# The last chunk's first half of quantised rows goes through DRAM and is transposed by DMA instead of by TensorE, in a kernel that fuses a selective scan layer and a ternary feed-forward layer

## Chip, cores and metric

The kernel runs on the 8 cores of one Trainium2 chip, one sequence of 2048 rows per core, with no traffic between the cores. The metric is the device time of the slowest core in microseconds. A change of under about 2% isn't told from none by the verdicts on this kernel.

## The reference

Each of the 8 sequences x (2048 rows of 1024) goes through two residual layers:

```
x = x + attn(layernorm(x))     # selective scan over time, 2048 channels, 16 states each
x = x + ffn(layernorm(x))

ffn(x): gate = silu(bitlinear(x, w_gate)); up = bitlinear(x, w_up)
        return bitlinear(gate * up, w_down)                # inner size 4096
bitlinear(x, w): einsum(act_quant(x), weight_quant(w))
act_quant(x):    s = 127 / clip(max(abs(x), -1), 1e-5); round(x * s) / s
```

weight_quant gives -1, 0 or 1 times a mean. What the change touches is act_quant ahead of w_down: gate * up of a row is scaled by the row's maximum, rounded to integers and multiplied by the ternary w_down.

## The kernel before

The 2048 rows of a core go in four chunks (p or ch, 0 to 3) of 512 rows. A chunk has 4 groups of 128 rows (b, 0 to 3); half h holds the groups 2h and 2h+1. Work is laid out by hand in slots of time: the scan takes slots 0 to END, 256 per chunk, with one step of 128 channels by 512 rows each on VectorE, and all other work of a chunk (input products, output product o, feed-forward g, u, d) is spread over the slots of the next. The last chunk's o, g, u and d can only come after the scan, in slots from END on; `last_parts` (L140) writes their order. A planner turns the wished slots into TensorE's order, one part a slot, with a PSUM bank of the least recently freed for each, and derives from it when each part's result is evicted, and by whom. Every other engine's list, SyncE's DMA queue included, is sorted by slot (`put`), and each engine runs its own list in order.

The parts after the scan are: `g` and `u` (gate and up, L1641), each 8 matmuls of 128x512 for one group of rows and 512 of the 4096 inner columns; `d` (down, L1667), 8 parts of 8 matmuls for one half and 512 output columns; `iqt` and `q2t` (L1605, L1612), transposes by TensorE: 4 matmuls of 128x128 against the identity into a bank, copied out by VectorE (L1378) or ScalarE (L1167).

The product gate * up lies in `gu`, rows on partitions. Once a half has its 32 g and u parts, VectorE computes the scale and quantises each group in two passes (`quantise`, L1434 and L1437) in place. The down product needs these rows with the inner index on partitions. In chunks 0 to 2 this is done through DRAM, all on SyncE's queue: `q2_store` (L914) writes a group, 1 MB in pieces of 256 bytes, to `q2_s`, and two `q2_turn` (L922) per half, in the following called turns, load half of it each, 1 MB, transposed into `q2F`. They wait until both groups are stored, and the first d part of a half waits for both. `q2F` shares its memory with `gu`. In chunk 3 TensorE does it: 16 `q2t` units per half, each 4 blocks of 128x128, into `xs`, which the scan no longer needs. Half 0's units stand between g and u parts 48 and 49 of 64, half 1's between the two halves' d parts.

Weights come from DRAM through a ring of five buffers `wF`, 512 KB each, by `w_load` (L822) on the same queue of SyncE. A load waits until the tile that lies five back has been used, and a queue item behind it waits as well. After the scan a tile serves two parts, so two groups of 8 matmuls.

Of the kernel before, what the change touches and what calls it, by code (L numbers as in the profile page):

```python
# [18 lines left out]
CH, NCH = 512, 4  # L19
# [29 lines left out]
def d_parts(p, h):  # L49
    return [(("d", p, h, d), s) for d in range(2) for s in range(8)]  # L50
# [84 lines left out]
def q2t_parts(h):  # L135

    return [(("q2t", 2 * h + j, q), 0) for q in range(8) for j in range(2)]


def last_parts():  # L140
    p = NCH - 1
    o = o_parts(p, 0)
    out = [(END + 4 + i, q) for i, q in enumerate(o[4:7])]
    out += [(END + 8, o[3]), (END + 9, o[7])]
    out += [(END + 11 + i, q) for i, q in enumerate(o_parts(p, 1))]
    out += [(END + 27 + i, q) for i, q in enumerate(iqt_parts(0) + iqt_parts(1))]
    gu = gu_parts(p, 0) + gu_parts(p, 1)
    out += [(END + 32 + i, q) for i, q in enumerate(gu[:16])]
    out += [(END + 48 + i, q) for i, q in enumerate(iqt_parts(2) + iqt_parts(3))]
    out += [(END + 52 + i, q) for i, q in enumerate(gu[16:48])]  # L150
    out += [(END + 84 + i, q) for i, q in enumerate(q2t_parts(0))]
    out += [(END + 100 + i, q) for i, q in enumerate(gu[48:])]
    out += [(END + 116 + i, q) for i, q in enumerate(d_parts(p, 0))]
    out += [(END + 138 + i, q) for i, q in enumerate(q2t_parts(1))]
    out += [(END + 154 + i, q) for i, q in enumerate(d_parts(p, 1))]
    return out


# [154 lines left out]
for _p in range(NCH):  # L313
    _t1 = EVICT["u", _p, 7, 1][1]
    _t2 = EVICT["u", _p, 7, 3][1]
    for _h, _t in ((0, _t1), (1, max(_t2, _t1 + 4))):
        put("dve", _t + 2, "qscale", _p, _h)
        put("dve", EVICT["d", _p, _h, 0][1] - 1, "beta", _p, _h)
        for i in range(2):
            put("dve", _t + 4 + 2 * i, "q2a", _p, 2 * _h + i)  # L320
            put("dve", _t + 5 + 2 * i, "q2", _p, 2 * _h + i)
            if _p < NCH - 1:
                put("sp", _t + 7 + 2 * i, "q2store", _p, 2 * _h + i)
        if _p < NCH - 1:
            put("sp", _t + 13, "q2turn", _p, _h, 0)
            put("sp", _t + 13, "q2turn", _p, _h, 1)


XT = []
# [215 lines left out]
def build_program():  # L545
# [973 lines left out]
    def tensor_program(te):  # L1519
# [34 lines left out]
        def part(key, s):  # L1554
# [12 lines left out]
            elif kind in "xz":  # L1567
                _, ch, c = key
                if kind == "x" and ch < 2:
                    if ch == 0:  # L1570
                        te.wait_ge(s_cast[CAST["x", c // 2]], 16)
                    wt = blk(wx0, c, 1024)
                else:
                    wt = weights(key, s)
                if kind == "x" and c == 0:
                    if ch < 2:
                        te.wait_ge(s_actev, ACT_ORD["tr", 4 * ch + 3, 1])
                    else:
                        te.wait_ge(s_xnF, 16 * (ch - 1))
                src = xqF if ch == 0 else xnF  # L1580
                if kind == "z" and ch == 2 and SLOT[key, s] < SL + N:
                    te.wait_ge(s_xnG, 16)
                    src = xnG
                for k in range(DC):
                    m = te.matmul(b0[:, :], blk(wt, k, 128), blk(src, k),  # L1585
                                  start=(k == 0), stop=(k == DC - 1))
            elif kind == "tr":
                _, tg, h = key
                te.wait_ge(s_ln1, tg + 1)
                for d in range(4):  # L1590
                    at = tg % 2 * D + (4 * h + d) * 128
                    m = te.matmul(b0[:, d * 128:d * 128 + 128], nb[:, at:at + 128],
                                  ident[:, :], start=True, stop=True)
            elif kind == "wt":
                te.wait_ge(s_w, key[1] * EC + key[2] + 1)
                for b in range(4):
                    m = te.matmul(b0[:, b * 128:b * 128 + 128], blk(wv, b, 128),
                                  ident[:, :], start=True, stop=True)
            elif kind == "iqt":
                _, b, q = key  # L1600
                n = NBUSE["ln2d", 4 * (NCH - 1) + b]
                te.wait_ge(s_ln2, 4 * (NCH - 1) + b + 1)
                for d in range(4):
                    at = n % 2 * D + (4 * q + d) * 128
                    m = te.matmul(b0[:, d * 128:d * 128 + 128], nb[:, at:at + 128],  # L1605
                                  ident[:, :], start=True, stop=True)
            elif kind == "q2t":
                _, b, q = key
                te.wait_ge(s_q2, 4 * (NCH - 1) + b + 1)
                for k in range(4):  # L1610
                    at = b * II + (4 * q + k) * 128
                    m = te.matmul(b0[:, k * 128:k * 128 + 128], gu[:, at:at + 128],  # L1612
                                  ident[:, :], start=True, stop=True)
            elif kind == "bc":
                ch = key[1]
                if s == 0:
                    te.wait_ge(s_wbc, 16)
                    te.wait_ge(s_actev, ACT_ORD["x", ch, EC - 1])
                for k in range(8 * s, 8 * s + 8):
                    m = te.matmul(b0[0:32, :], blk(wbc, k, 32),  # L1620
                                  blk(xs, ch % 2 * EC + k),
                                  start=(k == 0), stop=(k == EC - 1))
            elif kind == "bt":
                te.wait_ge(s_actev, ACT_ORD["bc", key[1]])
                for b in range(4):
                    m = te.matmul(b0[:, b * 32:b * 32 + 32], blk(BCsb, b, 128),
                                  ident[0:32, 0:32], start=True, stop=True)
            elif kind == "ms":
                te.wait_ge(s_asum, key[1] + 1)
                m = te.matmul(b0[:, 0:1], ones[:, :], asum[:, :], start=True, stop=True)  # L1630
            elif kind in "gu":
                _, p, ic, b = key
                wt = weights(key, s).bitcast(FP8)
                if kind == "g" and ic == 0 and b % 2 == 0:
                    if p == NCH - 1:
                        te.wait_ge(s_actev, ACT_ORD["iqt", b + 1, 1])
                    else:
                        te.wait_ge(s_xqF, 16 * (2 * p + b // 2 + 1))
                for k in range(DC):
                    at = b // 2 * 2048 + k * 256 + b % 2 * 128  # L1640
                    m = te.matmul(b0[:, :], xqF[:, at:at + 128], blk(wt, k),  # L1641
                                  start=(k == 0), stop=(k == DC - 1))
            elif kind == "o":
                _, p, h, d = key
                wt = weights(key, s)
                if p == NCH - 1 and s == 3:
                    te.wait_ge(s_yb, NCH * EC)
                elif h == 0 and d == 0 and s == 0:
                    te.wait_ge(s_ybr, 64 * p + (64 if p < NCH - 1 else 48))
                for k in range(4):  # L1650
                    for j in range(2):
                        at = (4 * s + k) * CH + (2 * h + j) * 128
                        m = te.matmul(ps[BANK[key][j]][:, :], ybr[:, at:at + 128],  # L1653
                                      blk(wt, k), start=(s == 0 and k == 0),
                                      stop=(s == 3 and k == 3))
            else:
                _, p, h, d = key
                wt = weights(key, s).bitcast(FP8)
                q2 = xs if p == NCH - 1 else q2F
                if p == NCH - 1 and d == 0:  # L1660
                    te.wait_ge(*turned(h, s))
                elif d == 0 and s == 0:
                    te.wait_ge(s_q2F[h], 32 * (p + 1))
                for k in range(4):
                    for j in range(2):
                        at = h * 8192 + (4 * s + k) * 256 + j * 128
                        m = te.matmul(ps[BANK[key][j]][:, :], q2[:, at:at + 128],  # L1667
                                      blk(wt, s % 2 * 4 + k),
                                      start=(s == 0 and k == 0),
                                      stop=(s == 7 and k == 3))  # L1670
# [84 lines left out]
```

## Time and profile before

| | us |
|---|---|
| median of 3 runs | 2307.01 |
| lowest, highest run | 2302.16, 2402.81 |
| the profiled execution | 2303.65 |
| its span on the slowest core (4) | 2301.9 |
| span of the other cores | 2274.7 to 2300.8 |

The profile is of one execution. Its span runs from the first instruction to the last on the slowest core; the execution's time holds a little more. Times in the rows are microseconds from the span's start. The scan ends at about 2077 us of it, and the part on which the change bears is the tail behind it. SPq is SyncE's DMA queue: the duration of a row there is how long the queue was held by issuing, and the time to landing runs from the issue to the data's arrival.

### The profile page before, as it was taken

To read this page: it belongs to the slowest core of one execution; us is meant where nothing else is said; L and a number is where in the kernel's file an instruction comes from. 1 tells how busy PE (TensorE), PEld (TensorE's weight loads), DVE (VectorE), ACT (ScalarE), POOL (GpSimd) and SP (SyncE) were. 2 spreads that over 40 slices of the span, in tenths; PEclk is the share of its full clock that TensorE was granted. 3 is DMA by queue.
4 is the path that set the end of the run, shared out by engine and by line. 5 is a ranking of instruction groups with operands and counts; after the bars stand their busy time and mean duration, and the time that the engine had idled before them with its cause. 6 is when DMAs were issued, how large, how long until landed. Compare 5 with 4: busy or idle time off the path is not lost.

```text
span 2301.9 us, 34693 instructions; the slowest of 8 cores (2274.7 to 2301.9 us)
## 1 busy us (share of the span) xinstructions
PE 1858.5 (81%) x9115; PEld 899.7 (39%) x9270; DVE 1831.8 (80%) x1984; ACT 1519.0 (66%) x2529; POOL 1401.2 (61%) x1207
## 2 busy tenths in 40 slices
PE   6795666676578787778898998988978988986998
PEld 3342333332234343334444444444433444443444
DVE  2776877799798688899878999889889898885451
ACT  3677988787577887686456787884446767442640
POOL 1576777786666566467776677667766677781000
PEclk9797788787699899899999999999989999998999
DMA  9859999987899665967855537364665373755443
GB/s 170 211 120 239 221 253 219 248 221 205 284 297 276 187 208 180 259 217 170 262 188 186 156 110 188 124 166 140 207 203 144 110 192 102 195 189 167 153 137 122
DMA packets 295709, 438.91 MB, mean 191 GB/s; under 512 B 160992, under 2 KB 201312, under 8 KB 295520
## 3 DMA queue, kind: packets, MB, share of 16 engines
q1 hardware_dynamic: 288464, 415.58, 60.7%
q0 software_dynamic: 7056, 21.11, 6.3%
q8 instruction: 83, 1.36, 0.2%
q14 instruction: 106, 0.87, 0.1%
HBM read 374.23 MB, written 80.35 MB: 197 GB/s over the span
## 4 chain that ended last, share of the span: by engine, by line
PE 41%; DVE 20%; issue 10%; DMA 10%; ACT 9%; SPq 5%; DVEq 4%; POOL 1%; ACTq 0%; POOLq 0%
DVE H_t L1481 11%; PE ps L1641 10%; PE ps L1667 6%; PE ps L1585 5%; PE u_ps L1693 4%; PE y_ps L1678 4%; PE ps L1565 3%; ACT a_t L1121 3%; DMA xt<-x 3%; PE ps L1653 2%; PE u_ps L1641 2%; DMA pf<-w_u 2%; SPq L958 1%; PE u_ps L1667 1%; SPq L922 1%
## 5 line engine op out<-in xcount | busy, mean ns | idle before, releaser
L1077 POOL TENSOR_TENSOR hc<-H_t,Cb 128x512 bf16<-128x512 f32 x1024 | 1224.0, 1207 | 616.9 <-DVE H_t L1481 609.3
L1481 DVE TENSOR_TENSOR_SCAN H_t<-a_t,h_state,u_ps 128x512 f32<-128x512 f32 x1024 | 1253.8, 1264 | 104.1 <-PE u_ps L1693 77.5
L1121 ACT ACTIVATE a_t<-dtb,A_all 128x512 f32<-128x512 bf16 x1024 | 680.0, 713 | 165.3 <-DVE H_t L1481 164.9
L1693 PE MATMUL u_ps<-diag,wT 128*128 128x256 bf16 x2048 | 332.6, 288 | 209.6 <-DVE H_t L1481 205.8
L1641 PE MATMUL ps<-wF,xqF 128*128 128x512 fp8e4 x1736 | 423.2, 391 | 57.8 <-ACT gu L1196 47.1
L1678 PE MATMUL y_ps<-hc,ident 128*128 128x512 bf16 x934 | 304.6, 402 | 82.5 <-POOL hc L1077 68.6
L1693 PEld LDWEIGHTS u_ps<-diag,wT 128*128 128x128 bf16 x2048 | 199.9, 102 | 394.3 <-issue 296.2
L1641 PEld LDWEIGHTS ps<-wF,xqF 128*128 128x128 bf16 x1736 | 170.3, 100 | 256.2 <-issue 89.8
L1565 PE MATMUL ps<-xs,wF 128*128 128x512 bf16 x1003 | 250.6, 393 | 4.9 <-ACT szev L1190 2.5
L1115 ACT COPY h_state<-H_t 128x2 f32<-128x2 f32 x384 | 71.8, 187 | 220.8 <-DVE H_t L1481 219.1
L1667 PE MATMUL ps<-wF,q2F 128*128 128x512 fp8e4 x768 | 181.7, 384 | 2.5 <-ACT wT L1173 1.5
L1678 PEld LDWEIGHTS y_ps<-hc,ident 128*128 128x128 bf16 x1024 | 95.9, 101 | 193.9 <-issue 113.8
L1585 PE MATMUL ps<-xnF,wI 128*128 128x512 bf16 x552 | 142.6, 403 | 19.4 <-ACT szev L1190 13.4
L1565 PEld LDWEIGHTS ps<-xs,wF 128*128 128x128 bf16 x1024 | 103.2, 101 | 113.8 <-issue 18.8
L1385 DVE SCALAR_TENSOR_TENSOR gu<-ps,suam,gu 128x512 bf16<-128x512 f32 x112 | 82.9, 740 | 79.6 <-PE ps L1641 74.5
L1267 ACT ACT_TABLE_LOAD x97 | 124.5, 1283 | 1.7
L1263 ACT ACT_TABLE_LOAD x97 | 124.5, 1283 | 1.5
L1653 PE MATMUL ps<-wF,ybr 128*128 128x512 bf16 x418 | 107.8, 397 | 7.1 <-ACT xs L1151 2.6
L1667 PEld LDWEIGHTS ps<-wF,q2F 128*128 128x128 bf16 x768 | 75.8, 99 | 81.8 <-issue 7.1
L1224 ACT ACTIVATE pf<-pf 128x1024 f32<-128x1024 f32 x96 | 100.2, 1044 | 5.5 <-DMA pf<-w_u 5.4
L1131 ACT ACTIVATE spt<-ps,bcap 128x512 f32<-128x512 f32 x64 | 43.4, 678 | 78.1 <-PE ps L1565 76.0
L1585 PEld LDWEIGHTS ps<-xnF,wI 128*128 128x128 bf16 x568 | 57.7, 103 | 83.1 <-issue 33.8
(149 smaller groups left out, 1789.5 us busy)
## 6 DMA issues: line engine op xcount, KB each, us to landing
wF<-wq_s SPq DMA_DIRECT2D x192, 512.0 KB, 3.9
pf<-w_g SPq DMA_DIRECT2D x64, 512.0 KB, 9.2
pf<-w_u SPq DMA_DIRECT2D x64, 512.0 KB, 9.9
wF<-wout_s SPq DMA_DIRECT2D x64, 512.0 KB, 5.1
wF<-wdt_s SPq DMA_DIRECT2D x62, 512.0 KB, 5.8
pf<-w_d SPq DMA_DIRECT2D x44, 512.0 KB, 5.5
wI<-win_s SPq DMA_DIRECT2D x72, 256.0 KB, 5.5
xt<-x SPq DMA_DIRECT2D x28, 512.0 KB, 7.5
```

What stands on the lines that cost most here:

```text
L1077: gp.tensor_tensor(blk(hc, t % RC), blk(H_t, t % RH), blk(Cb, t % N), ALU.mult).then_inc(s_hc, 1)
L1121: sc.activation(blk(a_t, tau % RA), blk(dtb, k % 3), ACTF.Exp, scale=A_all[:, tau % SL:tau % SL + 1]).then_inc(s_exp, 1)
L1263: sc.preload_act_table_set("silu_and_others")
L1267: sc.preload_act_table_set("natural_log_exp_and_others")
L1481: ve.tensor_tensor_scan(blk(H_t, tau % RH), blk(a_t, tau % RA), u_tile(tau), h_state[:, at:at + 1], ALU.mult, ALU.add).then_inc(s_scan, 1)
L1565: m = te.matmul(b0[:, :], blk(wt, k, 128), blk(xs, ch % 2 * EC + k), start=(k == 0), stop=(k == EC - 1))
L1585: m = te.matmul(b0[:, :], blk(wt, k, 128), blk(src, k), start=(k == 0), stop=(k == DC - 1))
L1641: m = te.matmul(b0[:, :], xqF[:, at:at + 128], blk(wt, k), start=(k == 0), stop=(k == DC - 1))
L1653: m = te.matmul(ps[BANK[key][j]][:, :], ybr[:, at:at + 128], blk(wt, k), start=(s == 0 and k == 0), stop=(s == 3 and k == 3))
L1667: m = te.matmul(ps[BANK[key][j]][:, :], q2[:, at:at + 128], blk(wt, s % 2 * 4 + k), start=(s == 0 and k == 0), stop=(s == 7 and k == 3))
L1678: m = te.matmul(y_ps[:, :], ident[:, :], blk(hc, tau % RC), start=(tau % N == 0), stop=(tau % N == N - 1))
L1693: m = te.matmul(u_ps[:, at:at + 256], blk(wT[k % 3], b, 128), diag[:, dg:dg + 256], start=True, stop=True)
```

## The change

Half 0 of chunk 3 is now treated as in the other chunks. `last_parts` no longer has its 16 transposes by TensorE, and everything behind them moves up by 16 slots. Two stores are put on SyncE's queue, one per group, 4 slots apart, and two turns, 6 slots apart. The d parts of this half read `q2F` and wait for both turns. Half 1 of the chunk is left as it is. The first `put` of the diff stands in a loop over i (0 and 1); `_t` is the slot in which the last u part of the half has been evicted.

```diff
--- before.py
+++ after.py
@@ -147,12 +147,10 @@
     gu = gu_parts(p, 0) + gu_parts(p, 1)
     out += [(END + 32 + i, q) for i, q in enumerate(gu[:16])]
     out += [(END + 48 + i, q) for i, q in enumerate(iqt_parts(2) + iqt_parts(3))]
-    out += [(END + 52 + i, q) for i, q in enumerate(gu[16:48])]
-    out += [(END + 84 + i, q) for i, q in enumerate(q2t_parts(0))]
-    out += [(END + 100 + i, q) for i, q in enumerate(gu[48:])]
-    out += [(END + 116 + i, q) for i, q in enumerate(d_parts(p, 0))]
-    out += [(END + 138 + i, q) for i, q in enumerate(q2t_parts(1))]
-    out += [(END + 154 + i, q) for i, q in enumerate(d_parts(p, 1))]
+    out += [(END + 52 + i, q) for i, q in enumerate(gu[16:])]
+    out += [(END + 100 + i, q) for i, q in enumerate(d_parts(p, 0))]
+    out += [(END + 122 + i, q) for i, q in enumerate(q2t_parts(1))]
+    out += [(END + 138 + i, q) for i, q in enumerate(d_parts(p, 1))]
     return out
 
 
@@ -321,9 +319,14 @@
             put("dve", _t + 5 + 2 * i, "q2", _p, 2 * _h + i)
             if _p < NCH - 1:
                 put("sp", _t + 7 + 2 * i, "q2store", _p, 2 * _h + i)
+            elif _h == 0:
+                put("sp", _t + 8 + 4 * i, "q2store", _p, i)
         if _p < NCH - 1:
             put("sp", _t + 13, "q2turn", _p, _h, 0)
             put("sp", _t + 13, "q2turn", _p, _h, 1)
+        elif _h == 0:
+            put("sp", _t + 20, "q2turn", _p, 0, 0)
+            put("sp", _t + 26, "q2turn", _p, 0, 1)
 
 
 XT = []
@@ -1656,8 +1659,8 @@
             else:
                 _, p, h, d = key
                 wt = weights(key, s).bitcast(FP8)
-                q2 = xs if p == NCH - 1 else q2F
-                if p == NCH - 1 and d == 0:
+                q2 = xs if (p, h) == (NCH - 1, 1) else q2F
+                if (p, h) == (NCH - 1, 1) and d == 0:
                     te.wait_ge(*turned(h, s))
                 elif d == 0 and s == 0:
                     te.wait_ge(s_q2F[h], 32 * (p + 1))
```

TensorE's list (PE) around the removed units, before. ps0 to ps2, y_ps and u_ps are PSUM banks; L1641 is g and u, L1612 the transposes; the number behind x counts matmuls. The list is shown from the second transpose unit on; ahead of the first one, which goes to ps2, stands a u part into ps0.

```order
L1612 MATMUL u_ps<-ident,gu 128x128 x4
L1612 MATMUL ps1<-ident,gu 128x128 x4
L1612 MATMUL u_ps<-ident,gu 128x128 x12
L1612 MATMUL ps2<-ident,gu 128x128 x4
L1612 MATMUL y_ps<-ident,gu 128x128 x4
L1612 MATMUL ps0<-ident,gu 128x128 x4
L1612 MATMUL u_ps<-ident,gu 128x128 x4
L1612 MATMUL ps1<-ident,gu 128x128 x4
L1612 MATMUL u_ps<-ident,gu 128x128 x12
L1612 MATMUL ps2<-ident,gu 128x128 x4
L1612 MATMUL y_ps<-ident,gu 128x128 x4
L1641 MATMUL ps0<-wF,xqF 128x512 x8
```

The same place after the change, where L1644 is g and u:

```order
L1644 MATMUL ps0<-wF,xqF 128x512 x8
L1644 MATMUL ps2<-wF,xqF 128x512 x8
L1644 MATMUL u_ps<-wF,xqF 128x512 x8
L1644 MATMUL ps1<-wF,xqF 128x512 x8
L1644 MATMUL u_ps<-wF,xqF 128x512 x24
L1644 MATMUL y_ps<-wF,xqF 128x512 x8
L1644 MATMUL ps0<-wF,xqF 128x512 x8
```

Nothing stands any longer between the part into ps0 and the next, which goes to ps2 in place of ps0.

VectorE's list (DVE) at the same place, before: L1385 multiplies up into gate, L1405 takes maxima, L1378 copies transposes out.

```order
L1385 SCALAR_TENSOR_TENSOR gu<-y_ps,suam,gu 128x512
L1378 CAST xs<-ps2 128x4x128
L1385 SCALAR_TENSOR_TENSOR gu<-ps0,suam,gu 128x512
L1378 CAST xs<-u_ps 128x4x128
L1405 TENSOR_REDUCE pk<-gu 128x1 x2
L1378 CAST xs<-u_ps 128x4x128 x2
L1378 CAST xs<-ps0 128x4x128
L1378 CAST xs<-u_ps 128x4x128 x3
L1385 SCALAR_TENSOR_TENSOR gu<-ps1,suam,gu 128x512
```

And after (L1388 and L1408 are the former L1385 and L1405):

```order
L1388 SCALAR_TENSOR_TENSOR gu<-y_ps,suam,gu 128x512
L1388 SCALAR_TENSOR_TENSOR gu<-ps0,suam,gu 128x512
L1408 TENSOR_REDUCE pk<-gu 128x1 x2
L1388 SCALAR_TENSOR_TENSOR gu<-ps1,suam,gu 128x512
L1388 SCALAR_TENSOR_TENSOR gu<-u_ps,suam,gu 128x512
```

The eight copies are gone, and the order of the rest stays.

SyncE's queue (SP) from the last chunk's feed-forward weights (wq_s, 512 KB each) to the end, before:

```order
L822 DMA wF<-wout_s 128x2048 x8
L822 DMA wF<-wq_s 128x4096 x43
L930 DMA out<-xt 128x1024 x2
L822 DMA wF<-wq_s 128x4096 x5
L930 DMA out<-a_t 128x1024 x2
L1706 UNCONDITIONAL_BRANCH
```

And after. L825 are the weight loads, L917 the two stores, L925 the two turns, L933 the outputs:

```order
L825 DMA wF<-wout_s 128x2048 x8
L825 DMA wF<-wq_s 128x4096 x24
L917 DMA q_s<-gu 128x32x128
L825 DMA wF<-wq_s 128x4096 x2
L917 DMA q_s<-gu 128x32x128
L825 DMA wF<-wq_s 128x4096 x4
L925 DMA_TRANSPOSE q2F<-q_s 128x4096
L825 DMA wF<-wq_s 128x4096 x3
L925 DMA_TRANSPOSE q2F<-q_s 128x4096
L825 DMA wF<-wq_s 128x4096 x10
L933 DMA out<-xt 128x1024 x2
L825 DMA wF<-wq_s 128x4096 x5
```

The stores stand behind the loads of tiles 23 and 25 of gate and up (counted from 0), the turns behind that of tile 29 and that of the first down tile; two weight loads stand between the stores and three between the turns. What was one run of 43 loads is cut by four other entries.

## Rows read from the trace of the kernel before

**Rows 1.** Spans of the cores: the slowest.
```profile
core 4: 2301.9 us, clock 0.922
```

**Rows 2.** Tail: length, busy of PE, PEld, DVE, ACT, POOL, clock, DMA share, GB/s.
```profile
2120.00:2140.00 20.00, 20.00 (x95) 9.01 (x94) 7.31 (x11) 13.67 (x14) 0.00 (x0) 1.00 0.41 131
...
2200.00:2220.00 20.00, 18.58 (x131) 10.08 (x130) 10.26 (x17) 12.34 (x17) 0.00 (x0) 1.00 0.34 108
2220.00:2240.00 20.00, 20.00 (x94) 9.07 (x93) 10.00 (x18) 7.96 (x9) 0.00 (x0) 1.00 0.44 150
```

**Rows 3.** Chain that ended last: start, us, what.
```profile
2201.70 0.22 PE ps L1612 x4
...
2207.39 0.23 PE y_ps L1612 x4
2207.62 1.74 PE ps L1641 x8
...
2231.81 3.45 PE ps L1641 x16
...
2296.24 0.75 DVE a_t L1399
```

**Rows 4.** TensorE's waits from 2120 us on: total, times, longest.
```profile
PE u_ps L1612 <- DVE xs L1378: 1.6, 4, 0.9
PE ps L1612 <- DVE xt L1399: 0.5, 1, 0.5
PE u_ps L1667 <- DVE xs L1378: 0.5, 1, 0.5
```

**Rows 5.** Timeline of VectorE, 2180 to 2192 us: the rows of L1437.
```profile
2184.38 1.23 DVE L1437 TENSOR_SCALAR gu<-gu 128x4096 bf16<-128x4096 f16 x1
...
2187.56 1.23 DVE L1437 TENSOR_SCALAR gu<-gu 128x4096 bf16<-128x4096 f16 x1
```

**Rows 6.** Stores (L914) and turns (L922): all of them, then chunk 2's last turns.
```profile
L914 SPq DMA_DIRECT2D q_s<-gu x12: 388/389/471, 921.3 to 1977.7; - x12
...
DMA to landing us min/median/max: 6.4/7.5/10.4
...
L922 SPq DMA_TRANSPOSE q2F<-q_s x12: 3530/5295/12656, 941.5 to 1993.6; - x12
...
DMA to landing us min/median/max: 5.7/8.1/15.6
...
L922 SPq DMA_TRANSPOSE q2F<-q_s x2: 3876/5036/6197, 1987.3 to 1993.6; - x2
...
DMA to landing us min/median/max: 5.9/7.2/8.5
```

**Rows 7.** Weight loads: in the tail, its queue's timeline, and among turns.
```profile
L822 SPq DMA_DIRECT2D wF<-wq_s x12: 319/320/320, 2184.5 to 2228.4; - x12
...
DMA to landing us min/median/max: 3.1/3.2/4.0
...
2184.54 17.55 SPq L822 DMA_DIRECT2D wF<-wq_s  x6
...
L822 SPq DMA_DIRECT2D wF<-wq_s x5: 319/383/475, 1998.2 to 2008.0; - x5
...
DMA to landing us min/median/max: 4.6/7.0/10.1
```

**Rows 8.** Stretches around chunk 2's last turns, columns as in rows 2.
```profile
1985.00:1990.00 5.00, 4.95 (x27) 2.56 (x27) 4.99 (x6) 2.91 (x5) 3.94 (x5) 1.00 0.83 155
1990.00:1995.00 5.00, 5.00 (x27) 2.47 (x26) 5.00 (x6) 3.27 (x6) 4.31 (x4) 1.00 1.14 189
```

**Rows 9.** Queue's timeline there, the chain, and TensorE's wait.
```profile
1987.34 10.16 SPq L922 DMA_TRANSPOSE q2F<-q_s  x2
...
1998.22 4.57 DMA wF<-wq_s
...
PE ps L1667 <- DMA wF<-wq_s: 0.9, 1, 0.9
```

## The prediction

> **What bounds the kernel now.** I read five views, in this order: the spans of all cores, the stretches of the last 200 us, the chain that ended last in that stretch, TensorE's waits there, and the DMA queue's issues with their time to landing. The profiled execution took 2303.65 us, of which core 4, the slowest, spans 2301.9 [rows 1]; some 1.8 us lie around it. The reader should see that the change concerns only what follows the scan. There TensorE is the bound: from 2120 to 2240 us it is busy 20.00 us of 20 in every stretch but that of 2200 to 2220, at a granted clock of 1.00, while VectorE, ScalarE and the DMA engines (share 0.34 to 0.48) have room; three of the six stretches are shown [rows 2]. The chain agrees: it runs through gate and up matmuls (L1641) back to back, crosses the sixteen transpose units of the first half (L1612) from 2201.70 to 2207.62, goes on with gate and up matmuls up to 2235.26, and ends with the down matmuls at 2296.24 [rows 3]. In the whole tail TensorE waits 2.6 us for anybody, 1.6 of it for VectorE's casts out of the transposes' banks [rows 4].
>
> **What is removed.** The sixteen units of q2t for half 0 are 64 matmuls of 128 columns, with 8 evictions on VectorE and 8 on ScalarE. Their price is not their busy time but the hole that they leave in the chain: 2207.62 - 2201.70 = 5.92 us [rows 3]. On all of it the engine is occupied by them or waits for their banks, and nothing else of the path lies beside it. The evictions free time on engines that are not the bound and count for nothing. So the sum begins with -5.92 us. The fall of the other work is complete, as the gate and up units behind the hole only need weights and banks: before, twelve weight loads in this stretch landed 3.1 to 4.0 us after issue [rows 7], and each is issued four tiles ahead.
>
> **What is moved.** In the orders of TensorE and VectorE ahead of this text, nothing but the transposes goes; later units take other banks (ps2 for ps0, y_ps for ps2). The plan's banks could add or save a wait as large as the longest one for such a bank, 0.9 us [rows 4]; the gate and up units had none before, so I take 0 and keep 0.9 on either side.
>
> **What is added, with its clock times.** Let a tile be one 512 KB weight load. It feeds two groups of 8 matmuls of 1.73 us [rows 3], so 3.45 us. Five buffers mean that the load of tile k is issued when tile k-5 is done and is needed when tile k-1 is: 4 x 3.45 = 13.8 us of slack. Count the gate and up tiles of the last chunk from 0. In the new kernel tile 24 starts where q2t did, at 2201.70; tile 31 ends at 2201.70 + 8 x 3.45 = 2229.3, where the down matmuls of half 0 start and now wait for both turns.
> - The stores. SyncE's queue has store 0 behind load 23 (issued at 2184.54 before, the first of six in a row at 3.45 us each [rows 7]) and store 1 behind load 25 (2191.4). The quantised rows are ready at 2184.38 + 1.23 = 2185.6 and 2187.56 + 1.23 = 2188.8 [rows 5]. Store 0 thus goes out at 2185.6 and store 1 at 2191.8, the latter not held up by its data at all. Behind store 0 stands load 24, due only at 2187.9: no load is held up. A store takes 0.39 us of the queue and lands 6.4 to 10.4 us after issue [rows 6], so both are in memory by 2202.2.
> - Turn 0 stands behind load 29, due when tile 24 ends, 2205.2. It starts at about 2205.5, and its wait for the stores is then over by 3 us or more. The twelve turns of the earlier chunks held the queue for 3.53 to 12.66 us, 5.3 in the median, and landed after 5.7 to 15.6, 8.1 in the median [rows 6]. At the median the queue is free at 2210.8. Load 30, due 2208.6, goes out 2.2 us late. Even with the longest landing of a load among turns, 10.1 us [rows 7], it is there at 2220.9, before tile 30 begins (2222.4).
> - Turn 1 stands behind loads 30, 31 and the first down tile's, which is due when tile 27 ends, 2215.5. It starts at 2215.9, frees the queue at 2221.2 and lands at 2224.0, 5.3 us before the down matmuls want it. The next down load, due 2219.0, is out at 2221.2 and lands by 2231.3 at worst; it is needed at 2229.3 + 3.45 = 2232.8.
>
> All of it hides under gate and up matmuls, so the added term is 0. If the cover fails, its upper end follows from the slowest turn of the twelve: 12.66 us on the queue and 15.6 to landing [rows 6]. Load 30 goes out at 2218.2; with 10.1 us to land it is 5.9 us late. Turn 1 starts at 2219.3, lands at 2234.9 (5.6 late, no more than the delay already there), and the next down load goes out at 2232.0, lands at 2242.1 and is 3.5 us late against 2235.2 + 3.45. Together at most 9.4 us of stall. I take 0, since the nearest rows in time, load and shape are those of the chunk before (half 1): 6.2 and 3.9 us on the queue, 8.5 and 5.9 us to landing, with the DMA engines at shares of 0.83 to 1.14 [rows 6, 8]. That stage still shows the danger: there both turns stand directly behind one another, the queue was held 10.16 us, the weight load behind them landed 4.57 us after issue, and TensorE waited 0.9 us for it [rows 9]. Here three loads stand between the turns.
>
> **The sum.** -5.92 + 0 = -5.9 us. Against the profiled execution that is 2303.65 - 5.9 = 2297.8 us, and against the median of the runs shown, 2307.01, it is 2301.1; the median is 3.4 us above the profiled run, and I forecast against the median. It is 0.26% of the time, while a measurement of this kernel tells about 2% from no change.
>
> **Rivals.**
> - *The turn takes the place of the transposes.* The down matmuls of half 0 wait on both turns. If turn 1 alone is as slow as the slowest, it lands at 2215.9 + 15.6 = 2231.5, 2.2 us late, and the gain shrinks to 3.7 us: 2303.3. If it lands 5.9 us late, nothing is left: 2307. For it speaks that a way through memory of 38 us (2185.6 to 2224.0) replaces 5.9 us of TensorE; against it, that 2215.9 leaves it 13.4 us, while half of the twelve landed within 8.1, and the last two before it in 8.5 and 5.9 [rows 6].
> - *The queue is blocked, and the time is longer.* This is the other side. SyncE's queue is held by the turns, the weight loads behind them are late, and TensorE waits for both. It decides from the point where turn 0 holds the queue for over 9 us and loads then land in 10 us. At the ends above it costs 9.4 - 5.9 = +3.5 us: 2310.5. For it speaks the wait of 0.9 us at L1667 [rows 9]; against it, that the tail carries no other DMA work than weight loads at 150 GB/s or so [rows 2].
> - *A turn is paid by the block.* Each turn moves 32 blocks of 128 x 128. If they were processed one after another at a fixed price, the two turns would decide the stretch. By the rows the price is at most 15.6 / 32 = 0.49 us a block, which leads to the same 2310.5. The Trainium skill, page "VectorE: DVE Perf Modes", section "The three transpose paths", gives 1309 ns for such a block by DMA against 390 ns by TensorE, which speaks against this change. By it two turns would be an estimated 2 x 32 x 1.309 = 83.8 us, the down matmuls would start 60 us late, and the time would be about 2361. The trace disagrees: 5.7 to 15.6 us per turn is 0.18 to 0.49 us a block.
> - *The change doesn't do what it says.* The units are taken out of the plan and the orders show them gone on both engines and the turns in SyncE's queue, so I give this next to nothing.
>
> **How the numbers follow.** The forecast has a chance of 0.80, the late turn 0.08, the blocked queue 0.08, a price per block far beyond the rows 0.01, and 0.03 is left for what I don't see. The range begins at the lowest run shown, 2302.16 - 5.9 - 0.9 = 2295.4, less a us of scatter, 2294; it ends at the blocked queue's 2310.5 and a little scatter, 2312. The forecast's own scatter is that of the runs, some 5 us. No case reaches 2% below; only a price per block beyond the rows and the unseen reach 2% above. So faster 0.01, within 2% 0.97, slower 0.02.
>
> **What would show each step.** In the changed kernel's profile the chain should go from gate and up straight on, with L1612's counterpart only before the last half, and 5.9 us less between the end of tile 23 and the down matmuls. The turns should stand about 10 us apart, each 4 to 7 us on the queue and landed in 6 to 9. TensorE should show no wait for q2F and none, or under a microsecond, for wF. I am wrong if the first down matmul of half 0 waits for q2F, if gate and up tiles 30 and 31 or the second down tile wait for their weights, or if the clock in the tail falls below 1.00, which nothing here explains.

## The result, and the profile after

| | before | changed |
|---|---|---|
| median of 22 runs, us | 2309.98 | 2301.56 |
| lowest, us | 2302.16 | 2294.13 |
| the profiled execution, us | 2303.65 | 2302.22 |
| its slowest core's span, us | 2301.9 (core 4) | 2300.7 (core 5) |
| tail, mean of 8 cores, us | 180.8 | 174.9 |

The ratio of times is 0.9965, with a 95% interval of 0.9951 to 0.9980: 8.1 us less of 2309, between 4.6 and 11.3. That is 0.35%, so by the 2% bound no change. In some executions of both kernels the cores of one die run at a lower granted clock and the time is some per cent longer: the medians count these, the ratios and their intervals do not, and of e3 below, which had no other executions, only the four undisturbed cores are read. Executions, and the eight cores within one, differ by more than the 0.35%, since the scan ahead of the tail ends up to 27 us apart. So I read the change in a quantity in which that scatter is left out, here called the tail: from the first gate matmul of chunk 3 to the start of the last eviction, on one core. Before it is 180.4 to 181.1 us on the eight cores, after 174.5 to 175.2. The difference of the means is 5.9 us, where 5.9 had been forecast.

What spread the tails have among the cores comes from their first 16 matmuls, at whose start the granted clock is at its lower level of 0.50. On cores 0 and 4, before (two rows of the timeline):

```profile
2095.18 5.56 PE L1641 MATMUL u_ps<-wF,xqF 128*128 128x512 fp8e4 x16 [6.86 <-ACT xqF L1163]
2116.48 4.90 PE L1641 MATMUL u_ps<-wF,xqF 128*128 128x512 fp8e4 x16 [6.86 <-ACT xqF L1163]
```

From 2 to 4 us after their start core 4 has a clock of 0.85 and core 0 one of 0.51. Without the duration of these 16, the rest of the tail is 175.5 us on each of the eight cores before and 169.6 on each of the eight after, 5.93 us less. What a wait costs is read against this 169.6 below (in e5 and e6 less the 5.5 us of half 1's transposes, which they remove).

The chain that ended last, changed kernel, core 5 (start, us, what), answers to [rows 3]:

```profile
2202.88 1.73 PE y_ps L1644 x8
2204.60 3.45 PE ps L1644 x16
...
2230.50 1.73 PE y_ps L1644 x8
2232.23 1.73 PE ps L1644 x8
2233.95 0.22 PE ps L1670
```

The gate and up matmuls pass over the place of the transposes without a gap. This core is 4.6 us later than core 4 was before: the down matmuls of half 0 start at 2233.95 against the forecast's 2229.3. With that shift the forecast clock times can be laid beside the queue's timeline of the same core:

```profile
2190.32 0.39 SPq L917 DMA_DIRECT2D q_s<-gu  x1
2192.59 4.05 SPq L825 DMA_DIRECT2D wF<-wq_s  x2
2196.73 0.39 SPq L917 DMA_DIRECT2D q_s<-gu  x1
2199.50 10.68 SPq L825 DMA_DIRECT2D wF<-wq_s  x4
2210.27 6.71 SPq L925 DMA_TRANSPOSE q2F<-q_s  x1
2217.07 3.47 SPq L825 DMA_DIRECT2D wF<-wq_s  x3
2220.63 5.56 SPq L925 DMA_TRANSPOSE q2F<-q_s  x1
```

Stores: forecast 2185.6 and 2191.8, plus 4.6 is 2190.2 and 2196.4, measured 2190.32 and 2196.73. Turns: forecast 2205.5 and 2215.9, shifted 2210.1 and 2220.5, measured 2210.27 and 2220.63. The two turns held the queue 6.7 and 5.6 us where the median of the earlier ones was 5.3. From the rows of the two turns and of the four weight loads around them, with their time to landing:

```profile
L925 SPq DMA_TRANSPOSE q2F<-q_s x1: 6707/6707/6707, 2210.3 to 2210.3; - x1
...
DMA to landing us min/median/max: 10.5/10.5/10.5
...
L925 SPq DMA_TRANSPOSE q2F<-q_s x1: 5562/5562/5562, 2220.6 to 2220.6; - x1
...
DMA to landing us min/median/max: 7.6/7.6/7.6
...
L825 SPq DMA_DIRECT2D wF<-wq_s x4: 320/448/516, 2217.1 to 2226.3; - x4
...
DMA to landing us min/median/max: 4.3/4.7/5.4
```

Turn 1 is there at 2220.63 + 7.6 = 2228.2, 5.7 us before it is wanted. These weight loads landed in 4.3 to 5.4 us, far from the 10.1 that the range had allowed for. TensorE's waits on core 5 after the first gate parts, which answer to [rows 4]:

```profile
PE u_ps L1670 <- DVE xs L1381: 0.5, 1, 0.5
PE ps L1615 <- DVE xt L1402: 0.4, 1, 0.4
PE u_ps L1615 <- DVE xs L1381: 0.2, 1, 0.2
```

Nobody waits for q2F or wF, on any of the eight cores. What was traded shows in the DMA share of the stretches (columns as in [rows 2]):

```profile
2180.00:2200.00 20.00, 20.00 (x94) 9.08 (x93) 12.68 (x20) 11.83 (x12) 0.00 (x0) 1.00 0.69 176
2200.00:2220.00 20.00, 20.00 (x95) 9.04 (x94) 7.66 (x12) 11.77 (x12) 0.00 (x0) 1.00 1.10 262
2220.00:2240.00 20.00, 20.00 (x94) 9.06 (x93) 10.66 (x18) 6.67 (x8) 0.00 (x0) 1.00 0.82 241
```

Where TensorE was busy 18.58 us of 20 it now is busy all the time, and the DMA engines went from a share of 0.34 to 1.10 in that stretch.

### The profile page after: what moved, and what is told of

Read it like the earlier page. It is cut to its first block, busy times and chain, and to the rows that moved or that the text cites. A ratio compares the mean times of both kernels' runs of the same rounds, so it can differ in the third digit from the quotient of the medians.

```text
span 2300.7 us, 34649 instructions; the slowest of 8 cores (2275.3 to 2300.7 us)
## 1 busy us (share of the span) xinstructions
PE 1867.4 (81%) x9206; PEld 897.5 (39%) x9206; DVE 1828.2 (79%) x1976; ACT 1514.8 (66%) x2521; POOL 1398.3 (61%) x1207
## 4 chain that ended last, share of the span: by engine, by line
PE 43%; DVE 19%; ACT 10%; issue 10%; DMA 8%; DVEq 4%; SPq 3%; POOL 1%; ACTq 0%; POOLq 0%
DVE H_t L1484 11%; PE ps L1644 10%; PE ps L1670 7%; PE ps L1588 5%; PE u_ps L1696 5%; PE y_ps L1681 4%; PE ps L1568 4%; ACT a_t L1124 3%; PE ps L1656 3%; DMA xt<-x 3%; PE u_ps L1644 2%; ACT L1266 1%; PE u_ps L1670 1%; ACT pf L1227 1%; SPq L961 1%
## 5 line engine op out<-in xcount | busy, mean ns | idle before, releaser
L1644 PE MATMUL ps<-wF,xqF 128*128 128x512 fp8e4 x1728 | 421.0, 391 | 60.8 <-ACT gu L1199 50.1
L1681 PE MATMUL y_ps<-hc,ident 128*128 128x512 bf16 x1024 | 326.7, 403 | 80.6 <-POOL hc L1080 74.7
L1644 PEld LDWEIGHTS ps<-wF,xqF 128*128 128x128 bf16 x1728 | 169.7, 100 | 257.9 <-issue 92.1
L1670 PE MATMUL ps<-wF,q2F 128*128 128x512 fp8e4 x832 | 209.2, 389 | 1.6 <-ACT wT L1176 1.5
L1388 DVE SCALAR_TENSOR_TENSOR gu<-ps,suam,gu 128x512 bf16<-128x512 f32 x111 | 82.2, 741 | 76.3 <-PE ps L1644 71.2
L1670 PEld LDWEIGHTS ps<-wF,q2F 128*128 128x128 bf16 x832 | 82.8, 100 | 90.3 <-issue 9.5
```

The lines of the kernel that those rows point to most:

```text
L1644: m = te.matmul(b0[:, :], xqF[:, at:at + 128], blk(wt, k), start=(k == 0), stop=(k == DC - 1))
L1670: m = te.matmul(ps[BANK[key][j]][:, :], q2[:, at:at + 128], blk(wt, s % 2 * 4 + k), start=(s == 0 and k == 0), stop=(s == 7 and k == 3))
L1681: m = te.matmul(y_ps[:, :], ident[:, :], blk(hc, tau % RC), start=(tau % N == 0), stop=(tau % N == N - 1))
```

## The experiments

Each has a profile of all eight cores, so eight tails. A ratio of times is given for those with six executions or more.

**e1: removal alone.** Stores and turns are dropped and the transposes stay out. The down product of half 0 then multiplies whatever lies in `xs`, so half 0 of the last chunk is not computed.

```diff
-            elif _h == 0:
-                put("sp", _t + 8 + 4 * i, "q2store", _p, i)
...
-        elif _h == 0:
-            put("sp", _t + 20, "q2turn", _p, 0, 0)
-            put("sp", _t + 26, "q2turn", _p, 0, 1)
...
-                q2 = xs if (p, h) == (NCH - 1, 1) else q2F
+                q2 = xs if p == NCH - 1 else q2F
...
+                elif d == 0 and s == 0 and p == NCH - 1:
+                    te.wait_ge(s_q2, 4 * p + 2)
```

> The changed kernel without its two stores and two turns: the transposes of half 0 are left out altogether, and the down product of half 0 multiplies what lies in xs, so half 0 of the last chunk is not computed. The tail, from the first gate matmul of chunk 3 to the start of the last eviction, was 180.8 us before (mean of 8 cores, 180.4 to 181.1) and is 174.9 in the changed kernel (174.5 to 175.2). Theory (the DMA work is hidden whole): tail 174.9 +- 0.3, the same as the changed kernel, ratio of times to before 0.9975. Rival (the added DMA work costs something, and removal alone is worth more, as the measured 8.1 us might mean): tail 172.5 to 174, ratio 0.9965 or less.

Measured: tails of 174.7 to 175.3, mean 175.1; ratio 0.9968, interval 0.9955 to 0.9981. Without the first 16 matmuls it is 169.6 on every core, as in the changed kernel to 0.01 us. So the added DMA work costs nothing there, and the removal is worth the whole 5.93 us; the 0.2 us between the means of the two kernels lies in those 16 matmuls.

**e2: the DMA work alone.** The kernel before with stores and turns added, the turns into `xnF`, which is free by then. They stand 16 slots later than in the changed kernel, as the 16 units are still there.

```diff
+            elif _h == 0:
+                put("sp", _t + 8 + 4 * i, "q2store", _p, i)
...
+        elif _h == 0:
+            put("sp", _t + 36, "q2turn", _p, 0, 0)
+            put("sp", _t + 42, "q2turn", _p, 0, 1)
...
```

> The kernel before with the two stores and two turns added at the changed kernel's places, the turns writing into xnF, which nobody reads then; TensorE's transposes stay and nobody waits for the turns. Theory (added work is free): tail 180.8 +- 0.3 us and ratio 1.000, with turns of 4 to 8 us on the queue. Rival (it delays weight loads or slows something else): tail longer by 1 us or more, with TensorE waits for wF at L1641's or L1667's counterpart.

Measured: tails of 180.7 to 181.1, mean 181.0, against 180.8; ratio 0.9992, interval 0.9978 to 1.0005. TensorE's waits are those of [rows 4] and no others. Without the first 16 matmuls the tail is 175.5 on seven cores, as before, and 175.35 on the eighth. With e1 this splits the change in its two terms: -5.93 for what is removed, 0 for what is added.

**e3: both turns in one piece, as in the other chunks.**

```diff
-                put("sp", _t + 8 + 4 * i, "q2store", _p, i)
+                put("sp", _t + 7 + 2 * i, "q2store", _p, i)
...
-            put("sp", _t + 20, "q2turn", _p, 0, 0)
-            put("sp", _t + 26, "q2turn", _p, 0, 1)
+            put("sp", _t + 13, "q2turn", _p, 0, 0)
+            put("sp", _t + 13, "q2turn", _p, 0, 1)
```

> The changed kernel with stores and turns at the slots that the other chunks use: both turns one behind the other, behind the weight load of tile 26, four loads earlier than now. Theory (what matters is the queue held in one piece): the queue stands from about 13 us before tile 28 should start until both turns are out, 10 to 14 us, so the loads of tiles 27 and on go out about 10 us late with 13.8 us of slack and 3.2 to 10 us to landing; TensorE waits 0.5 to 5 us for wF, tail 175.5 to 180 us. Rival (queue order is irrelevant as the slack covers it): tail 174.9, no wait for wF.

Measured: the tails of cores 0 to 3 are 175.2, 179.4, 179.5 and 176.2 us, with one wait for wF of 0.4, 2.4, 2.5 and 1.3 us. On core 1:

```profile
PE y_ps L1644 <- DMA wF<-wq_s: 2.4, 1, 2.4
```

```profile
2193.94 6.66 SPq L825 DMA_DIRECT2D wF<-wq_s  x2
2202.12 10.16 SPq L925 DMA_TRANSPOSE q2F<-q_s  x2
2212.37 27.17 SPq L825 DMA_DIRECT2D wF<-wq_s  x11
```

The queue is held by both turns until 2212.37, and the loads that were due in those ten microseconds come late. The blocked queue, my rival on the slower side, is real. That it is the three weight loads between the turns that keep it out isn't shown by this run alone, since both turns also stand four loads earlier; e7 below leaves them in their place and doubles the first, and TensorE waits for wF there as well. On cores 1 and 2 a wait of 2.4 and 2.5 us cost 4.3: see the last section.

**e4: turn 1 too late.**

```diff
-            put("sp", _t + 26, "q2turn", _p, 0, 1)
+            put("sp", _t + 34, "q2turn", _p, 0, 1)
```

> The changed kernel with turn 1 put 8 slots later, behind the weight load that is due when the down matmuls of half 0 should start. Theory (those matmuls start when the last turn has landed): turn 1 is issued 0.5 to 1 us after that point and lands 6 to 10 us later, so TensorE waits 6.5 to 11 us for q2F; tail 181.5 to 186 us, longer than before the change. Rival (something else sets the start): tail 174.9 to 176.

Measured: tails of 185.8 to 186.8, mean 186.3, which is above the 181.5 to 186 expected, though TensorE's waits of 8.6 to 9.6 us are not. Each of them cost 1.7 to 2.5 us more than its own length: see the last section. On core 1:

```profile
PE ps L1670 <- DMA q2F<-q_s: 9.3, 1, 9.3
```

So the down matmuls do start when the last turn has landed, and the gain rests on the place of one line in SyncE's list. At 8 slots later the kernel's tail is 5.4 us longer than before the change.

**e5: both halves by DMA.** The 16 units of half 1 are taken out too; its stores follow at `_t + 3` and `_t + 5`, its turns at `_t + 11` and `_t + 13`, where `_t` is now half 1's.

```diff
-    out += [(END + 122 + i, q) for i, q in enumerate(q2t_parts(1))]
-    out += [(END + 138 + i, q) for i, q in enumerate(d_parts(p, 1))]
+    out += [(END + 116 + i, q) for i, q in enumerate(d_parts(p, 1))]
...
```

> Half 1 goes through DRAM as well, and TensorE transposes nothing of the quantised rows. Its transposes are 5.46 us of the chain before (2262.89 to 2268.35). After the last up part (time T) the rows are quantised at T+5.9 and T+8.6, stored by T+16 to T+19, and the turns go out one behind the other at about T+17.5 and T+23; the second lands at T+30 to T+33, while the down matmuls of half 0 end at T+27.6. Theory (wait and removed work add up on one path): TensorE waits 2.5 to 6 us for q2F ahead of half 1's down matmuls, tail 172 to 175.5 us, so 3 us better to no better than the changed kernel. Rival (blocked queue: weight loads behind the turns late): waits for wF of over 2 us on top, tail over 176.

Measured: waits of 7.1 to 9.7 us for q2F, tails of 179.0 to 180.8, mean 179.9; ratio 1.000, interval 0.998 to 1.002. The upper ends of what I expected were too low by 4 us in the wait and 5 in the tail. The queue's timeline on core 0, whose last up part ends at about T = 2237.9, shows where the wait comes from:

```profile
2243.82 0.39 SPq L921 DMA_DIRECT2D q_s<-gu  x1
2244.84 4.13 SPq L829 DMA_DIRECT2D wF<-wq_s  x1
2249.06 0.55 SPq L921 DMA_DIRECT2D q_s<-gu  x1
2249.70 6.75 SPq L829 DMA_DIRECT2D wF<-wq_s  x3
2257.58 7.50 SPq L929 DMA_TRANSPOSE q2F<-q_s  x1
2265.17 0.53 SPq L829 DMA_DIRECT2D wF<-wq_s  x1
2265.79 5.19 SPq L929 DMA_TRANSPOSE q2F<-q_s  x1
```

The weight load behind the first store held the queue for 4.13 us instead of 0.32. The second store is thus out at T+11.2, not T+8.6; turn 0 leaves at T+19.7 and holds the queue 7.5 us, turn 1 at T+27.9 and lands at T+35.2, 7.6 us after half 0's matmuls end at T+27.6. The first rival of the prediction, the wait that takes the place of the transposes, is what happens here: 5.46 us of TensorE's work for a wait of 8, which on core 0 costs 10, as the granted clock falls to 0.50 with it.

**e6: both halves, each turn awaited where its blocks are read.** As e5, but half 1's down matmuls begin with turn 0 alone.

```diff
-                if d == 0 and s == 0:
+                if (p, h, d, s) == (NCH - 1, 1, 0, 0):
+                    te.wait_ge(s_q2F[1], 32 * p + 16)
+                elif (p, h, d, s) == (NCH - 1, 1, 0, 4):
+                    te.wait_ge(s_q2x, 16)
+                elif d == 0 and s == 0:
...
```

> As the run before, but the down matmuls of half 1 wait for turn 0 alone first and for turn 1 only at their fifth part, 6.9 us later, when they first read its blocks. Theory: turn 0 lands at T+24 to T+28, turn 1 at T+30 to T+33 against T+34.5, so hardly a wait is left; tail 174.9 - 5.4 = 169.5 us (up to 171 if turn 0 is late), ratio to before about 0.995. Rival (blocked queue): waits for wF, tail 171 to 175.

Measured: waits of 0.6 to 4.1 us, tails of 170.1 to 175.2, mean 172.2; ratio 0.9959, interval 0.9934 to 0.9985. By the mean that is 2.7 us less than the changed kernel and 1.2 more than the upper end expected. Core 6 with 175.2 has nothing of the gain, and the slowest core sets the time: it waited 3.5 us in one piece, and its clock then was 0.84 and 0.50 in the stretches of 5 us from 2265 and 2270. Core 5 lost 3.9 us for a wait of 2.2, while core 1, which waited 3.1 and 1.0, kept a clock of 1.00 and lost little more than that.

**e7: one more turn ahead of turn 0**, a copy into `xnF`: the suspected cost doubled.

> The changed kernel with one more turn ahead of turn 0 (a copy of it into xnF, which nobody reads): the suspected cost doubled at its place. Theory (slack of 13.8 us): the queue is held by two turns in one piece, 10 to 14 us; load 30 goes out 8 to 11 us late and has 3 to 6 us left to land, in which the loads just behind turns needed 4.3 to 5.4 us in the changed kernel. TensorE waits 0 to 4 us for wF, and none for q2F; tail 175 to 179 us. Rival (each turn costs the path its whole time on the queue once it isn't hidden): tail 180 or more.

Measured: tails of 175.1 to 177.6, mean 176.3, with waits for wF of 0 to 2.1 us and for q2F of 0 to 1.2. The queue was held by two turns for 13.2 us in one piece (core 6: 7.08 and 6.08) and this cost 1.3 us on average, so the slack was nearly what the 13.8 us make it. That q2F was awaited at all was not expected: turn 1 held the queue for 10.4 us on core 7, where that wait was longest, and for 8.4 on core 6, which had none.

**e8 and e9: half 1 in two ways.** TensorE transposes the first blocks of each group, which the down matmuls read first, DMA the rest, into `xnF` and `xqF`. e8 leaves 8 units to TensorE (16 of 32 blocks) and has one turn, e9 leaves 4 (8 blocks) and has two. Only the order for e8 is shown; stores and turns stand at e5's slots.

```diff
-    out += [(END + 122 + i, q) for i, q in enumerate(q2t_parts(1))]
-    out += [(END + 138 + i, q) for i, q in enumerate(d_parts(p, 1))]
+    out += [(END + 116 + i, q) for i, q in enumerate(q2t_parts(1)[:8])]
+    out += [(END + 124 + i, q) for i, q in enumerate(d_parts(p, 1))]
...
```

> Half 1 of the last chunk in two ways: TensorE transposes the blocks 0 to 15 of each group (8 units), DMA the blocks 16 to 31 (two stores of 0.5 MB, one turn into xnF), which the down matmuls first read 2.7 + 6.9 us after those of half 0 end (T+27.6; T is the end of the last up part). In the run with both halves by DMA the first turn of half 1 went out at T+19.9 and held the queue 7.5 us; stores of half the size should let it out at T+16 to T+18 and it lands by T+28, against T+37.2. Theory (removed work counts in full as long as no wait appears): tail 174.9 - 2.7 = 172.2 +- 0.4 us on all cores, no wait for xnF, granted clock 1.00 throughout, ratio to before 0.996. Rival (turns and stores near the end hold weight loads): waits for wF, tail above 173.5.

> As the run before, but TensorE transposes only the blocks 0 to 7 (4 units), DMA the blocks 8 to 31 in two turns, 1 MB into xnF and 0.5 MB into xqF. The first turn should be out at T+18 to T+20 and land at T+26 to T+29 against T+27.6 + 1.4 + 3.45 = T+32.4, the second at T+30 to T+34 against T+39.3. Theory: tail 174.9 - 4.1 = 170.8 +- 0.5 us on all cores with no wait, ratio to before 0.9955. Rival (queue order): the weight loads between and behind the turns are late, waits for wF of 0.5 to 3 us and with them a fallen clock, tail 171.5 to 176, worse than TensorE's eight units.

Measured, e8: tails of 172.4 to 173.0, mean 172.7, no wait for DMA, clock 1.00; ratio 0.9970, interval 0.9957 to 0.9984. The mean is 0.5 us above the 172.2 expected, just outside the 0.4 allowed; there is a wait of 1.1 us for a bank that VectorE frees. e9: 172.2 to 172.8 on seven cores, 174.8 on core 4, mean 173.0; ratio 0.9965, interval 0.9949 to 0.9982. Here I was wrong by 2 us, and neither the DMA nor the queue was the reason. With only 4 units left, TensorE is through with them before VectorE has copied them out (core 0):

```profile
2270.36 0.69 DVE L1401 CAST xs<-u_ps 128x512 bf16<-128x512 f32 x1 [12.63 <-PE u_ps L1635]
2270.97 0.74 DVE L1422 SCALAR_TENSOR_TENSOR xt<-ps,beta,xt 128x512 f32<-128x512 f32 x1
2271.63 0.74 DVE L1422 SCALAR_TENSOR_TENSOR xt<-u_ps,beta,xt 128x512 f32<-128x512 f32 x1
2272.29 0.68 DVE L1401 CAST xs<-u_ps 128x512 bf16<-128x512 f32 x1
```

```profile
2273.11 0.38 PE L1702 MATMUL ps<-wF,xs 128*128 128x512 fp8e4 x1 [2.19 <-DVE xs L1401]
```

In VectorE's list two evictions of the down product stand between the two copies, and the first down matmul of half 1 waits 2.2 us.

**e10: the changed kernel again**, beside e8 and e9.

> The changed kernel unchanged, beside the two runs above on the same chip: tail 174.9 +- 0.3 us, no wait for q2F or wF after the first gate part, ratio to before 0.9975 by the sum of 5.9 us; the 8.1 us measured at first would be 0.9965, and repeat if it is real.

Measured: tails of 174.6 to 175.3, mean 175.0; ratio 0.9953, interval 0.9917 to 0.9990. The tail repeats to 0.1 us, and to 0.01 without its first 16 matmuls; the ratio is too wide to say anything on 5.9 against 8.1.

**e11: e9 with the four units copied out by ScalarE**, which has nothing to do there.

```diff
-            EVICT[_key] = ("act" if _key[2] % 2 else "dve", _t + 1)
+            EVICT[_key] = ("act", _t + 1)
```

> The run with three quarters of half 1 by DMA, and all four remaining transpose units copied out by ScalarE, which is idle there, instead of two by VectorE. In that run TensorE waited 2.2 us on seven of eight cores for a VectorE copy that stood behind two evictions of the down product (0.74 us each). Theory: the first down part waits for two ScalarE copies of 0.6 us behind two units of 0.22 us, some 0.9 to 1.3 us instead of 2.2; tail 172.8 - 1.1 = 171.7 +- 0.4 us, clock at 1.00 on all cores, no wait for xnF or xqF. Rival (the bank or the turn is late next, so the wait only changes its name): tail 172.4 to 172.8. Either way 2 to 3 us of 2300 are below what the timed runs tell apart from the changed kernel.

Measured: tails of 170.8 to 171.3, mean 171.2, and the whole list of TensorE's waits from the gate parts on, on core 0, is

```profile
PE ps L1702 <- ACT xs L1190: 0.7, 1, 0.7
```

The ratio to before is 0.9937, interval 0.9917 to 0.9958. Against e9 the tail is 1.5 us shorter on the seven cores that kept their clock there, and 1.5 us of wait are gone, so VectorE's order was the cause. It is the best kernel of the study: 9.8 us of tail less than before and 3.9 less than the changed kernel on every core, without the first 16 matmuls.

## Why the prediction was right

- *The bound.* TensorE was called the bound of the tail, its clock 1.00 from 2120 us on. After the change it is still that, at 20.00 us of 20 between 2180 and 2240.
- *The term removed, 5.92 us.* Right: 5.93 on every core, by the changed kernel and by e1 alone. The hole in the chain was the price, not the busy time.
- *The term moved, 0 +- 0.9.* Right: the other banks changed the sum of TensorE's waits around half 1's transposes from 1.0 to 1.1 us, if half 0's 1.6 us are left out.
- *The term added, 0.* Right: e2 gives 0.0. The places of stores and turns came out to 0.3 us. One step of its working was wrong: a store was put at 0.39 us of the queue. The load behind it is held as well, 3.6 and 4.9 us on the profiled core instead of 0.32, and the trace of the kernel before already showed that in chunk 2 (last section). In this change it fell into slack; in e5, where I used the same 0.39, it made the second store 2.6 us late.
- *The turns' size.* Somewhat low: 5.6 and 6.7 us on the queue against 5.3, 7.6 and 10.5 to landing against 8.1. The 10.5 is outside the 6 to 9 that the prediction gave as its sign; the slack took it up.
- *The late turn.* Its condition was stated right, and e4 shows its price: 9.3 us late (core 1) costs not 9.3 but 11.5 us. The prediction had priced every us of wait at one us, which the runs do not bear out.
- *The blocked queue.* It exists: e3 puts the turns in one piece and TensorE waits 0.4 to 2.5 us. The gain stays positive even so on the four cores read. The point from which it decides was put too far off: with a landing of 10 us, turn 0 may hold the queue for 2222.4 - 2205.5 - 10 = 6.9 us by the prediction's own times, not 9. It held it for 6.7, so the margin lay in the loads, which landed in 4.3 to 5.4 us.
- *A turn paid by the block.* The trace had spoken against it before, and the new turns land in 7.6 and 10.5 us, 0.24 and 0.33 us a block. The Trainium skill, page "VectorE: DVE Perf Modes", section "The three transpose paths", has 1309 ns for a block by DMA; the trace disagrees for a turn of 32 blocks by a factor of 4 to 5.5.
- *The time.* 2301.1 had been forecast, 2301.56 was measured. That is partly luck: it was made from a median of 2307.01, and with 22 runs the kernel before stands at 2309.98. The fair comparison is -5.9 against -8.1 with an interval of -11.3 to -4.6. Whether the 2.2 us in between are real stays open: 5.9 lies in the interval, so there may be nothing to explain. The mean over the eight cores' spans, which scatters less than their maximum, doesn't settle it. For e10 it fell by 6.5 us (+- 2.1) and for e1 by 6.3 (+- 2.8), which goes with the tail's 5.9; for e8 it fell by 11.1 (+- 2.8) and for e11 by 11.1 (+- 1.3), more than their tails' 8.1 and 9.8.

## What to carry to other kernels

Where the last engine works without a gap, as here, work moved from it to an idle path is worth its hole in the chain, as long as the result lands before its turn: draw up that timetable from the queue's issue times, since one line in the queue's list decided between 5.9 us won and 5.4 us lost (e4). Items that hold a queue for long belong between loads with slack, not behind each other, and what is behind a store of small pieces is held too. When a transposed operand is read in pieces, wait for each piece where it is read, and leave to the fast path only what is read first (e6, e8, e11).

## What the runs showed of the hardware that was not expected

**A wait of TensorE can cost more than itself, as the granted clock falls with it.** In e4 on core 1 TensorE waited 9.3 us and the tail grew by 11.5 against the changed kernel. Stretches of 5 us (busy PE, PEld, DVE, ACT, POOL, granted clock, DMA share, GB/s):

```profile
2220.00:2225.00 5.00, 3.78 (x18) 1.52 (x16) 1.80 (x3) 1.97 (x2) 0.00 (x0) 1.00 0.58 187
2225.00:2230.00 5.00, 0.00 (x0) 0.00 (x0) 4.41 (x9) 0.00 (x0) 0.00 (x0) 0.71 1.11 221
2230.00:2235.00 5.00, 1.93 (x5) 0.72 (x6) 2.23 (x3) 0.00 (x0) 0.00 (x0) 0.50 0.36 82
2235.00:2240.00 5.00, 5.00 (x19) 2.02 (x18) 0.00 (x0) 0.00 (x0) 0.00 (x0) 0.77 0.08 16
2240.00:2245.00 5.00, 5.00 (x25) 2.25 (x23) 0.00 (x0) 0.00 (x0) 0.00 (x0) 1.00 0.57 197
```

Full speed is 2.4 GHz and 0.50 is the lower level of 1.2. The clock falls during the wait and stays low into the work behind it: in the stretch from 2235 the engine is busy throughout and gets 19 matmuls done instead of 25. In e3 on core 1 a wait of 2.4 us cost 4.3, with a clock of 0.75 and 0.91 in the two stretches from 2215 on.

**The same wait costs one core the clock and the others not.** In e9 all eight cores waited 2.2 us at one place. On seven, the tail without its first 16 matmuls is 167.2 us, and core 0's clock was 1.00 in both stretches around the wait. On core 4 it is 168.9:

```profile
2270.00:2275.00 5.00, 2.81 (x26) 1.73 (x25) 2.74 (x5) 1.07 (x2) 0.00 (x0) 1.00 1.19 244
2275.00:2280.00 5.00, 5.00 (x16) 1.93 (x17) 0.00 (x0) 0.00 (x0) 0.00 (x0) 0.66 0.91 276
```

So a wait of 2 us is a risk of some 2 more (1.7 here and on core 5 of e6, 1.8 on core 1 of e3), and since the slowest core sets the time, one core is enough. What decides between them was not tried.

**A plain load behind a store of 256-byte pieces holds the queue.** In the changed kernel the load behind each store held it for:

```profile
L825 SPq DMA_DIRECT2D wF<-wq_s x1: 3564/3564/3564, 2192.6 to 2192.6; - x1
...
L825 SPq DMA_DIRECT2D wF<-wq_s x1: 4927/4927/4927, 2199.5 to 2199.5; - x1
```

In e1, which has the same list without stores and turns, every load from there on took 0.32 us (core 1):

```profile
L820 SPq DMA_DIRECT2D wF<-wq_s x17: 319/320/320, 2181.9 to 2237.2; - x17
```

The store itself shows 0.39 us, so its true price on the queue is 4 to 5 us and stands in its neighbour's row. The trace of the kernel before has it too, at the stores of chunk 2's last half:

```profile
1972.78 0.39 SPq L914 DMA_DIRECT2D q_s<-gu  x1
1973.26 3.98 SPq L822 DMA_DIRECT2D wF<-wq_s  x1
1977.67 0.39 SPq L914 DMA_DIRECT2D q_s<-gu  x1
1978.15 6.45 SPq L822 DMA_DIRECT2D wF<-wq_s  x1
```

With a smaller store the price is smaller. Behind the first store of half 1 the load took 4.1 us at 1 MB (e5, core 0), 2.2 and 3.4 at 0.75 MB (e9, cores 0 and 4), 2.0 and 0.9 at 0.5 MB (e8, cores 0 and 1). Whether it is the bytes or the number of pieces was not tried.
